# Attention and FFN on eight cores: paired score units, three banks for wide products, and transposes moved between engines

## The edit

Five things change together. Wide products use three banks (0 to 2) in the chunks after the first stage, each taken singly (`next_bank`), and AV of those chunks uses bank 3. Scores of two units are issued one behind the other every six beats, into banks 4/5 and 6/7 (`attend`). Projection and down products do one half of the columns and then the other, each half in its own bank, evicted by itself (`ln1h`, `ln_head` with `parts`). The first two thirds of the down weights are loaded after a late query tile. Units 8 to 13 of chunk 0 are transposed by DMA.

```diff
+PERIOD, NORM2, LAG = 6, 4, 9
+DMA_UNITS = range(8, 14)
+WD_AFTER = 29
+def by_dma(u):
+    return u >= NU or u in DMA_UNITS
+def av_bank(u):
+    return 4 if u < NU else 3
...
+    pool = [0, 1, 2, 3]
     def next_bank():
-        b = min(range(4), key=lambda i: taken[i])
-        taken[b] = len(order)
+        b = min(pool, key=lambda i: taken[i])
+        taken[b] = clock[0]
         return b
     def next_pair():
-        b = min((0, 2), key=lambda i: max(taken[i:i + 2]))
-        taken[b] = taken[b + 1] = len(order)
-        return b
+        if len(pool) == 4:
+            b = min((0, 2), key=lambda i: max(taken[i:i + 2]))
+            pair = [b, b + 1]
+        else:
+            pair = sorted(sorted(pool, key=lambda i: taken[i])[:2])
+        first = int(taken[pair[1]] < taken[pair[0]])
+        taken[pair[first]] = clock[0]
+        taken[pair[1 - first]] = clock[0] + 0.5
+        return pair[0], pair[1], first
...
         def slot(self):
...
-            if self.c == 0 and 0 <= k - 2 < NU:
+            if 0 <= k - 2 < NU and u - 2 not in DMA_UNITS:
                 put("AT", u - 2)
...
             if 0 <= k - 1 < NU:
                 put("norm", u - 1)
-                if self.c > 0:
+                if u - 1 in DMA_UNITS:
                     put("ATD", u - 1)
+    def attend(c, beat):
+        u0 = NU * c
+        p, r = divmod(beat, PERIOD)
+        u = u0 + 2 * p
+        if p < NU // 2:
+            if r == 0:
+                put("S", u, 4)
+                put("S", u + 1, 6)
+                put("max", u, 4)
+                put("exp", u, 4)
+            if r == 1:
+                put("max", u + 1, 6)
+            if r == 2:
+                put("exp", u + 1, 6)
+                put("norm", u)
+                put("ATD", u)
+            if r == NORM2:
+                put("norm", u + 1)
+                put("ATD", u + 1)
+        p, r = divmod(beat - LAG, PERIOD)
+        if r == 0 and 0 <= p < NU // 2:
+            put("AV", u0 + 2 * p)
     def gu(c, m):
-        pb = next_pair()
-        put("G", c, m, pb)
+        bg = next_bank()
+        put("G", c, m, bg)
         yield
-        put("U", c, m, pb)
+        bu = next_bank()
+        put("U", c, m, bg, bu)
...
-    put("wd", 0)
-    put("wd", 1)
...
+                if n == WD_AFTER:
+                    put("wd", 0)
+                    put("wd", 1)
...
     def project(c, t):
-        pb = next_pair()
-        put("proj", c, t, pb)
+        lo, hi, first = next_pair()
+        put("proj", c, t, 0, lo, hi, first)
         yield
+        put("ln1h", c, t)
+        put("proj", c, t, 1, lo, hi, first)
         yield
-        put("ln1", c, t, pb)
+        put("ln1", c, t)
...
+    pool.remove(3)
     for c in range(NCK - 1):
-        att = Attn(c + 1)
         for beat, _ in enumerate(chunk(c)):
-            if beat % 3 == 0 and not att.done():
-                att.slot()
-            elif between and beat % 3 == 1:
-                put(*between.pop(0))
+            attend(c + 1, beat)
             tick()
...
                 elif kind == "down":
-                    _, c, ti, b, s = step
+                    _, c, ti, s, lo, hi, first = step
+                    n = s * 2 // NSUB ^ first
+                    s = s % (NSUB // 2)
+                    b = (lo, hi)[n]
...
                     for k in ks:
-                        for n in range(2):
-                            mm = t.matmul(bank(b + n)[:, 0:512],
-                                          H_v[:, k, ti * 128:(ti + 1) * 128],
-                                          wd_sb[:, k, n * 512:(n + 1) * 512],
-                                          start=k == 0, stop=k == HC - 1)
+                        mm = t.matmul(bank(b), H_v[:, k, ti * 128:(ti + 1) * 128],
+                                      wd_sb[:, k, n * 512:(n + 1) * 512],
+                                      start=k == 0, stop=k == HC - 1)
...
-            def ln_head(name, c, ti, b, use, rb, other, scale):
+            def ln_head(name, c, ti, use, rb, other, scale, parts=(0, 1)):
...
+                for i in parts:
+                    b, col = ((b1, 0), (b2, 3))[i]
+                    half = slice(512 * (b == hi), 512 * (b == hi) + 512)
+                    v.wait_ge(full[b], got(use, b))
+                    v.scalar_tensor_tensor(
+                        r[:, half], bank(b), scale, other[:, half],
+                        ALU.mult, ALU.add, accum_out=st[:, col:col + 1]).then_inc(free[b], 1)
...
                 elif kind == "wd":
                     h = step[1]
+                    if h == 0:
+                        b = qbank["Q", 3, 1]
+                        g.wait_ge(full[b], got(("Q", 3, 1), b))
```

More of the change, by code:

```diff
@@ L93, in flush, with __init__ @@
             tick()
+    pool = [0, 1, 2, 3]
     def next_bank():
-        b = min(range(4), key=lambda i: taken[i])
-        taken[b] = len(order)
+        b = min(pool, key=lambda i: taken[i])
+        taken[b] = clock[0]
         return b
     def next_pair():
-        b = min((0, 2), key=lambda i: max(taken[i:i + 2]))
-        taken[b] = taken[b + 1] = len(order)
-        return b
+        if len(pool) == 4:
[7 more added lines that the diff above has]
+        return pair[0], pair[1], first
     class Attn:
-        def __init__(self, c):
-            self.c, self.u0, self.k = c, NU * c, 0
+        def __init__(self):
+            self.k = 0
         def done(self):
@@ L113, in slot @@
         def slot(self):
-            k, u = self.k, self.u0 + self.k
+            k = u = self.k
             self.k += 1
-            if self.c == 0 and 0 <= k - 2 < NU:
+            if 0 <= k - 2 < NU and u - 2 not in DMA_UNITS:
                 put("AT", u - 2)
-            lo, hi = ((5, 6), (5, 7), (6, 7))[u % 3] if self.c > 0 else (5, 6)
             if k < NU:
-                put("S", u, lo, hi)
+                put("S", u, 5)
             if k >= 4 and k % 2 == 0:
@@ L123, in slot @@
             if k < NU:
-                put("softmax", u, lo, hi)
+                put("max", u, 5)
+                put("exp", u, 5)
             if 0 <= k - 1 < NU:
                 put("norm", u - 1)
-                if self.c > 0:
+                if u - 1 in DMA_UNITS:
                     put("ATD", u - 1)
+    def attend(c, beat):
[20 more added lines that the diff above has]
+            put("AV", u0 + 2 * p)
     def gu(c, m):
-        pb = next_pair()
-        put("G", c, m, pb)
+        bg = next_bank()
+        put("G", c, m, bg)
         yield
-        put("U", c, m, pb)
+        bu = next_bank()
+        put("U", c, m, bg, bu)
         nxt = c * HC + m + NWGU - 1
@@ L147, in down @@
         for s in range(NSUB):
-            put("down", c, t, pb, s)
+            put("down", c, t, s, lo, hi, first)
             if s == NSUB - 1:
@@ L206, in project @@
             later(14, lambda: put("bias", c, t + 2))
-    att = Attn(0)
+    att = Attn()
     due = 2
@@ L221, in make_order @@
             put(*between.pop(0))
+    pool.remove(3)
     for c in range(NCK - 1):
-        att = Attn(c + 1)
         for beat, _ in enumerate(chunk(c)):
-            if beat % 3 == 0 and not att.done():
-                att.slot()
-            elif between and beat % 3 == 1:
-                put(*between.pop(0))
+            attend(c + 1, beat)
             tick()
-        assert att.done()
         flush()
-        while between:
-            put(*between.pop(0))
     c = NCK - 1
@@ L242, in make_order @@
             tick()
-    pb = next_pair()
+    lo, hi, _ = next_pair()
     for n in range(2):
         for s in range(NSUB):
-            put("downh", c, NTC - 1, pb, n, s)
+            put("downh", c, NTC - 1, n, s, (lo, hi)[n])
             tick()
-        put("lasth", pb, n)
-    put("lastout", pb)
+        put("lasth", n, (lo, hi)[n])
+    put("lastout",)
     flush()
@@ L256, in psum_of @@
     kind = step[0]
-    if kind in ("KV", "Q", "x2T"):
+    if kind in ("KV", "Q", "x2T", "G", "U"):
         return (step[-1],)
     if kind == "S":
-        return step[2:]
+        return (step[2], step[2] + 1)
     if kind == "proj":
-        return (step[-1], step[-1] + 1)
-    if kind in ("G", "U"):
-        return (step[-1] + (kind == "U"),)
+        return (step[4 + (step[3] ^ step[6])],)
     if kind == "down":
-        return (step[3], step[3] + 1) if step[4] == 0 else ()
+        half = step[3] * 2 // NSUB ^ step[6]
+        return (step[4 + half],) if step[3] % (NSUB // 2) == 0 else ()
     if kind == "downh":
-        return (step[3] + step[4],) if step[5] == 0 else ()
+        return (step[5],) if step[4] == 0 else ()
     if kind in ("VT", "AT"):
         return (7,)
-    return (4,) if kind == "AV" else ()
+    return (av_bank(step[1]),) if kind == "AV" else ()
 def bank_turns(order):
@@ L309, in build_program @@
     turn = bank_turns(order)
-    pair = {use_of(s): s[3] for s in order if s[0] in ("proj", "G", "down")}
-    sbank = {s[1]: s[2:] for s in order if s[0] == "S"}
```

(187 more changed lines are left out.)

## The program it belongs to

```python
q = x @ q_w.T; k, v = split(x @ kv_w.T)
attn = softmax(einsum('bhnwd,bnud->bhnwu', qb, kb) * 64**-0.5)
out = einsum('bhnwu,bnud->bhnwd', attn, vb)
x = layernorm(x + out @ proj_w.T + proj_b)
h = silu(x @ (w_gate / 127).T) * (x @ (w_up / 127).T)
x = layernorm(x + h @ (w_down / 127).T)
```

## Where the time went without the edit

| | us |
|---|---|
| time, median of 3 runs (lowest to highest) | 707.15 (706.45 to 711.21) |
| the profiled execution: its own time | 708.53 |
| its span on the slowest core | 706.7 |

### Its profile

How to read it: one execution, slowest core, us unless ns; L and a number is a source line. 1 busy time by engine, 2 the same in 40 slices (tenths; PEclk the granted TensorE clock), 3 DMA queues, 4 the chain that set the end, 5 groups by cost and what they waited for, 6 DMA issues and landing times.

```text
span 706.7 us, 11353 instructions; the slowest of 8 cores (703.5 to 706.7 us)
## 1 busy us (share of the span) xinstructions
PE 684.8 (97%) x3614; PEld 309.5 (44%) x3614; DVE 376.7 (53%) x785; ACT 250.9 (36%) x735; POOL 90.3 (13%) x193
## 2 busy tenths in 40 slices
PE   6999989998999999999999999999999999999996
PEld 4454444443444444444444444444444444444442
DVE  0678753766876333777774316777772234433213
ACT  1465642454453113545550213554441121111012
POOL 6002001111111001111010101111110011110000
PEclk9999999999999999999999999999999999999998
DMA  8999902589659032798477124698681215443011
GB/s 115 164 187 291 332 29 93 177 173 231 173 140 208 31 61 103 199 204 211 120 179 149 45 75 164 194 220 198 133 207 49 60 68 200 150 149 119 1 60 59
DMA packets 85449, 101.14 MB, mean 143 GB/s; under 512 B 65808, under 2 KB 65808, under 8 KB 84368
## 3 DMA queue, kind: packets, MB, share of 16 engines
q0 software_dynamic: 17280, 67.90, 34.1%
q1 hardware_dynamic: 67968, 32.25, 22.5%
q10 hardware_dynamic: 144, 0.26, 0.1%
HBM read 56.62 MB, written 8.39 MB: 92 GB/s over the span
## 4 chain that ended last, share of the span: by engine, by line
PE 84%; DMA 5%; DVE 5%; issue 3%; ACT 2%; POOL 1%; DVEq 0%; ACTq 0%; POOLq 0%; SPq 0%
PE ps L434 46%; PE ps L613 22%; PE ps L562 8%; DMA xb<-xfc 4%; PE ps L510 2%; PE ps L545 2%; DMA at<-eb 2%; PE ps L624 1%; DVE rb L641 1%; ACT eb L833 1%; PE ps L526 1%; DVE nm L681 1%; DVE eb L700 1%; POOL hbuf L898 1%; PE ps L468 1%
## 5 line engine op out<-in xcount | busy, mean ns | idle before, releaser
L434 PE MATMUL ps<-xb,wgu_sb 128*128 128x512 bf16 x1536 | 341.5, 379 | 0.7 <-DVE rb L641 0.6
L434 PEld LDWEIGHTS ps<-xb,wgu_sb 128*128 128x128 bf16 x1536 | 145.8, 98 | 181.3 <-issue 13.1
L833 ACT ACTIVATE eb<-ps,nm 128x256 bf16<-128x256 f32 x256 | 118.0, 474 | 126.8 <-DVE nm L681 92.9
L613 PE MATMUL ps<-wdres,hbuf 128*128 128x512 bf16 x720 | 157.6, 379 | 0.0
L741 DVE SCALAR_TENSOR_TENSOR tb<-tb,ps 128x512 f32<-128x512 f32 x96 | 65.8, 686 | 92.1 <-ACT tb L858 91.9
L613 PEld LDWEIGHTS ps<-wdres,hbuf 128*128 128x128 bf16 x720 | 70.2, 98 | 84.9 <-issue 0.6
L809 ACT ACTIVATE x2s<-rb,ln 128x1024 bf16<-128x1024 f32 x31 | 35.6, 1150 | 160.1 <-DVE ln L646 160.1
L858 ACT ACTIVATE tb<-ps 128x512 f32<-128x512 f32 x96 | 56.8, 600 | 96.5 <-PE ps L434 96.3
L925 POOL DMA_DIRECT2D wgu_sb<-wgu x96 | 52.3, 549 | 230.9 <-PE ps L434 230.7
L746 DVE SCALAR_TENSOR_TENSOR hbuf<-tb,ps 128x512 bf16<-128x512 f32 x96 | 66.0, 688 | 21.0 <-PE ps L434 14.4
L641 DVE SCALAR_TENSOR_TENSOR rb<-ps,x2s 128x1024 f32<-128x1024 f32 x15 | 18.4, 1225 | 86.9 <-PE ps L613 86.9
(11 more groups left out here) (83 smaller groups left out, 327.7 us busy)
## 6 DMA issues: line engine op xcount, KB each, us to landing
wgu_sb<-wgu POOLq DMA_DIRECT2D x96, 512.0 KB, 3.7
rb<-xtm SPq DMA_DIRECT2D x16, 512.0 KB, 7.2
y<-rb SPq DMA_DIRECT2D x15, 512.0 KB, 2.7
wdres<-wd POOLq DMA_DIRECT2D x3, 2048.0 KB, 17.2
hbuf<-wq POOLq DMA_DIRECT2D x8, 256.0 KB, 15.5
wpsb<-wp POOLq DMA_DIRECT2D x2, 1024.0 KB, 41.4
rb<-brep POOLq DMA_DIRECT2D x4, 512.0 KB, 12.5
xb<-xfc POOLq DMA_DIRECT2D x2, 512.0 KB, 9.5
```

The source lines that it names most:

```text
L434: last = t.matmul(out, lhs, rhs, start=i == 0, stop=i == len(pieces) - 1, tile_position=tpos)
L613: mm = t.matmul(bank(b + n)[:, 0:512], H_v[:, k, ti * 128:(ti + 1) * 128], wd_sb[:, k, n * 512:(n + 1) * 512], start=k == 0, stop=k == HC - 1)
L833: ex = s.activation(e_sb[:, u % NE, x, :], bank(b)[:, wt * 256:(wt + 1) * 256], AF.Exp, bias=nm_sb[:, u % 4, x:x + 1], accum_out=sums_sb[: ...
```

## Forecast, written ahead of the run

TensorE was taken to bound the kernel almost everywhere (97% busy, full clock), so its own work and gaps count: 707.15 - 2.4 - 3.2 - 1.5 - 1 + 0.5 = 699.5 us, range 694 to 706.

## Timing with the edit

New time over old: 1.0057, so slower.

The change made the kernel a little slower: 712.04 us against 708.57 us (medians of 13 runs each), a ratio of 1.0057 with a 95% interval of 1.0043 to 1.0070. The forecast was 699.5 us.

A forecast was written before the change was run, and what follows sets the result against it.

The forecast's parts named there:

- six DMA transposes: First stage: six transposes of 0.53 us each leave TensorE, -3.2 us.
- the way to a slower kernel: TensorE waits 0.6 us for VectorE per pair, 2 us per new DMA-fed AV: 720 us; slower by over 1%: 0.06.
- Pairing the units: FFN chunks: two score units in a row save 0.20 us, AV alone adds 0.10; 24 pairs, -2.4 us.
- Three banks: Three wide banks instead of four, with VectorE at three quarters in the attention stretches, give back +0.5 us.
- The 2.11 us wait for a transpose in the first FFN chunk: TensorE's wait while DMA queues were nearly full; a changed order may halve it, -1 us.
- half-tile evictions: They free banks sooner; with six fewer PSUM copies on VectorE in the stage where it is 78% busy, -1.5 us.

## Review

### Why the prediction was wrong

The main cause of the measured outcome: six units of the first stage were given to DMA transposes at a time when the DMA engines were full of bias loads. The first one landed after 18.4 us, ScalarE waited 13.1 us for the buffer that it reads, and TensorE 11.15 us for ScalarE; then TensorE ran at the granted clock of 0.50 (1.2 GHz) for some microseconds more. The kernel after the change took 712.04 us. With those six units back on TensorE, and all else of the change kept, it took 700.88 us against 708.63 us before the change (ratio 0.9893).

That a transpose can take long to land could be read from the chain of the kernel before, in the first FFN chunk, beside a busy queue (start, us, what):

```profile
160.02 11.10 DMA at<-eb
```

- **The step that failed** was to put down six DMA transposes as a plain gain of 3.2 us (six transposes of 0.53 us off TensorE) and to price their danger, in the way to a slower kernel alone, at 2 us for each AV that they feed. Measured, the six units cost some 11 us (712.04 against 700.88). The price of 2 us was the only wait for a DMA transpose that TensorE shows before the change, 2.11 us. But a wait is what is left of a landing time after the slack. The landing itself was there: the 11.1 us of the line above, where the first two transposes of that chunk landed in 3.9 to 4.5 us. The first of the six units was issued at 66.9 us, in a stretch where the page before has the DMA engines at 9 tenths (17.7 to 88 us). With the bias loads cut to 32 of 1,024 columns, and the bias copy for later chunks loaded later, the first transpose lands in 4.2 us and the kernel takes 702.03 us; with 4 MB of down weights added behind the bias it takes 32.8 us and the kernel 725.55 us.
- **The place of the wait was wrong too.** I looked at AV, which reads the transpose. The first engine to stop was ScalarE, which wants to overwrite what the transpose still reads: with three buffers, unit 11 cannot start before the transpose of unit 8 has landed. ScalarE also empties the score banks, so TensorE stops one unit later.
- **The cost of the clock was not in the sum.** In the stretch from 80 to 85 us, with TensorE idle, the granted clock was 0.50; from 90 to 95 us it was 0.77 on average and then 1.00. Scores, AV and 16 products behind the wait took 0.22, 0.44 and 1.56 us longer than the same ones elsewhere, 2.2 us together.
- **Pairing the units was right to a tenth of a microsecond.** The forecast was that two units' scores in a row save 0.20 us, because the change to their shape is paid once, and that AV, now standing alone, pays 0.10 more: -0.10 a pair. Measured by the distances of the starts in one period of each kernel: 11.78 us before and 11.68 after; over 24 pairs that would be 2.4 us.
- **Three banks cost little**, though more than forecast (+0.5 us): where gate and up products waited for VectorE after the change, it was 0.94 and 0.59 us, 1.5 us in the whole trace. The 2.11 us wait for a transpose in the first FFN chunk is gone, for which I had counted half. The three FFN chunks with attention lost 4.2, 1.0 and 1.6 us on the slowest cores, 6.8 in all; pairing, that wait and the banks had been put at 2.9 together.
- **Taking transposes off TensorE was worth less than their time.** With the six units by DMA beside the reduced bias loads the first stage took 101.9 to 102.7 us on five cores, with all units on TensorE 103.1 to 104.6: 1.5 us in the mean for 3.2 us of work. In the first of the two TensorE waits 0.38 to 0.48 us for ScalarE before several units' scores, 1.6 us in all against 0.3.

Without the six units the forecast's sum is a gain of 7.6 - 3.2 = 4.4 us; measured it was 708.63 - 700.88 = 7.8 us. So the rest of the change was underrated by some 3 us. How much of the gain belongs to half-tile evictions (put at 1.5 us together with six fewer copies on VectorE), to the order of the weight loads and to the single banks was not tried apart.

### What to carry to other kernels

Before giving work to DMA, read the landing time of such a transfer beside the traffic that will run next to it, and count its packets: here many small ones got one turn for each large one. Then look not only for who reads the result, but for who wants to overwrite the source. In this kernel a DMA transpose beside an empty queue cost no wait of this kind, but did not beat TensorE either: with two units of the first stage transposed by DMA after the loads the kernel took 701.32 us, with none 700.88 us.

### What was unexpected of the hardware

- While both had work, the two DMA queues shared the engines nearly one packet for one packet whatever the sizes: 152 and 154, 162 and 162, 90 and 91 in 3 us, with 250 bytes on one side and 3.6 or 13 KB on the other. The transposes had a tenth or less of the bytes. The Trainium skill's page "DMA: Bandwidth & Descriptors", section "Queues, rings and completion order", says that each DMA engine takes the queues that have work in turn, a whole packet at a time. These counts agree; two stretches are not covered by them, the first 3 us after the issue (18 packets against 245) and, with the down weights, the last (112 in 3 us, with 6 of the other queue).
- The same transpose of 0.26 MB landed in 3.0 us alone, 18.4 us beside the bias loads and 32.8 us with down weights behind them. The issue of the transpose after it on the queue of SyncE, 1.2 us as a rule, stretched to 10.9 us beside the bias loads and 18.4 us with the down weights.
- While TensorE stood still its granted clock went to 0.50, and it was still at 0.77 on average from 90 to 95 us, though work had started again at 87.6.
